# The expert stage unrolled on a ring of 12 weight buffers, with the second matrices' refills issued from ScalarE's queue

**Profile.** How to read it: one execution, slowest core, us unless ns; L and a number is a source line. 1 busy time by engine, 2 the same in 40 slices (tenths; PEclk the granted TensorE clock), 3 DMA queues, 4 the chain that set the end, 5 groups by cost and what they waited for, 6 DMA issues and landing times. The chain is left out here.

```text
span 1783.1 us, 19166 instructions
## 1 busy us (share of the span) xinstructions
PE 952.8 (53%) x5772; PEld 663.3 (37%) x5772; DVE 1033.4 (58%) x2454; ACT 684.2 (38%) x1196; POOL 51.8 (3%) x64
## 2 busy tenths in 40 slices
PE   2477968877687836841111124444334444313978
PEld 2245546544333425630000023333333333213766
DVE  5354333200000025659989989999699999773211
ACT  1112222100000002334060089999699999101222
POOL 6400000000000000000000000000000000000000
PEclk9989955688888867875555555555555555555989
DMA  9200000299989510000000000000000000001520
GB/s 217 73 1 1 0 1 1 64 252 264 262 236 253 156 18 0 0 1 1 0 0 0 0 1 1 1 1 1 3 1 1 1 1 1 1 0 30 150 72 24
DMA packets 81471, 93.09 MB, mean 52 GB/s; under 512 B 5603, under 2 KB 67101, under 8 KB 81390
## 3 DMA queue, kind: packets, MB, share of 16 engines
q1 hardware_dynamic: 79726, 90.96, 19.8%
q0 software_dynamic: 1664, 1.18, 0.4%
HBM read 89.69 MB, written 2.44 MB: 52 GB/s over the span
## 5 line engine op out<-in xcount | busy, mean ns | idle before, releaser
L1507 PE MATMUL psum<-qk_int 32*111 32x333 bf16 x576 | 76.2, 518 | 468.6 <-DVE smin L1419 162.4
L1507 PEld LDWEIGHTS psum<-qk_int 32*111 32x111 bf16 x576 | 27.0, 164 | 506.3 <-issue 276.5
L1609 DVE SCALAR_TENSOR_TENSOR e<-e,qa,pw 111x333 f32<-111x333 f32 x288 | 145.3, 559 | 3.6 <-ACT e L1697 3.6
L1689 ACT ACTIVATE w<-psum,shc,qa 111x333 uint16<-111x333 f32 x252 | 137.1, 617 | 15.2 <-PE psum L1507 15.2
L1708 ACT ACTIVATE sm<-e,lsum 111x333 uint16<-111x333 f32 x288 | 141.3, 563 | 2.3
L1418 DVE TENSOR_REDUCE smax<-psum 111x1332 f32 x72 | 110.3, 1532 | 12.3 <-PE psum L1507 12.3
L1031 DVE COPY gT<-psum 128x384 f32<-128x384 f32 x32 | 16.3, 552 | 169.1 <-PE psum L1060 169.0
L1419 DVE TENSOR_REDUCE smin<-psum 111x1332 f32 x72 | 110.2, 1531 | 0.0
L1697 ACT ACTIVATE e<-r,qa 111x1332 f32<-111x1332 uint16 x72 | 101.2, 1406 | 11.8 <-DVE r L1598 11.8
L1070 PE MATMUL psum<-w2b,gT 128*32 128x192 f32 x768 | 98.0, 328 | 13.1 <-DVE gT L1031 13.1
L1742 PE MATMUL psum<-ident,sf 111*111 111x111 f16 x864 | 97.4, 302 | 9.2 <-DVE sf L1627 9.2
(11 more groups left out here) (324 smaller groups left out, 1859.2 us busy)
## 6 DMA issues: line engine op xcount, KB each, us to landing
w1b<-in_w SPq DMA_DIRECT2D x64, 576.0 KB
w2b<-in_w SPq DMA_DIRECT2D x64, 576.0 KB, 8.4
r_w<-in_W SPq DMA_DIRECT2D x16, 576.0 KB
out<-r_out SPq DMA_DIRECT2D x8, 249.8 KB
w1b<-in_b SPq DMA_DIRECT2D x64, 3.0 KB
g<-in_x,idx POOLq DMA_INDIRECT x50, 4.9
r_b<-in_B SPq DMA_DIRECT2D x8, 83.2 KB
h<-in_txt SPq DMA_DIRECT2D x4, 115.5 KB
```

The source lines that it names most:

```text
L1507: mm = pe.matmul(P[0:TP, bank + r, 0:T], qi[32 * r:32 * r + 32, u, g, TP * t:TP * t + TP], qi[32 * r:32 * r + 32, u, HG + g, 0:T], start=T ...
L1609: ins = dve.scalar_tensor_tensor(out=e[:, g % 2, hh, :], in0=e[:, g % 2, hh, :], scalar=qa[0:TP, 16:17], in1=pw[:, hh, :], op0=ALU.add, op ...
L1689: ins = act.activation(w[:, g % 2, hh, :], P[0:TP, hh, 0:T], ACT.Identity, bias=shc[:, 4 * g + hh:4 * g + hh + 1], scale=qa[0:TP, 4:5])
```

**Starting point.**

| | us |
|---|---|
| median of three runs | 1803.96 (1802.08 to 1805.26) |
| profiled execution, its span | 1783.1 |
| PE busy | 952.8 (53%) |
| PEld busy | 663.3 (37%) |
| VectorE busy | 1033.4 (58%) |
| ScalarE busy | 684.2 (38%) |
| mean DMA rate over the span | 52 GB/s |

**Task.**

```python
def _L0_ffn_ref(x, phi, scale, w1, b1, w2, b2):          # x: 8 x 333 x 192
    xn = _l2norm(x, axis=2)
    phin = scale * _l2norm(phi, axis=0)                  # 192 x 64 x 1
    logits = jnp.einsum('bmd,dnp->bmnp', xn, phin)
    d = jax.nn.softmax(logits, axis=1)
    c = jax.nn.softmax(logits.reshape(b_, m_, n_ * p_), axis=-1).reshape(b_, m_, n_, p_)
    xs = jnp.einsum('bmd,bmnp->bnpd', xn, d)
    h = jax.nn.gelu(jnp.einsum('bnpd,ndh->bnph', xs, w1) + b1[None, :, None, :], approximate=False)
    ys = jnp.einsum('bnph,nhd->bnpd', h, w2) + b2[None, :, None, :]
    y = jnp.einsum('bnpd,bmnp->bmd', ys, c)
    return y
...
h = h + _L0_ffn_ref(_layernorm(h, axis=-1), ...)         # w1: 64 x 192 x 768, w2: 64 x 768 x 192, float32
```

**Change tried.** There are twelve slots. Experts 0 to 7 are loaded by `tokens` as before, 8 to 11 by SyncE in `attention0`, in the place of freed tiles. Each partition of a first matrix now takes two neighbouring rows of it, and of a second matrix six, so that the piece in DRAM for a partition is contiguous; the reading of features in `dispatch` and of hidden units in GELU's output follows that order. The expert stage is one block of 16 groups of four experts without loop or barrier. Within a group the matmuls go round the four experts, instead of expert after expert. SyncE issues the refills of the first matrices, ScalarE those of the second ones and, per group, four stores of the outputs from SBUF into the SBUF tile that `combine` reads. `combine` is one block over eight images, without copies of its operands.

```diff
+RING = 12
-        w1b = se("w1b", [H2 + 1, WBUF, 2, HID])
-        w2b = se("w2b", [128, WBUF, HJ, C])
-            src = a["w1"][bass.ds(n, 1), :, :].rearrange("e (k p) f -> p (e k) f", k=2)
-            src = a["w2"][bass.ds(n, 1), :, :].rearrange("e (j p) c -> p (e j) c", j=HJ)
+        first_slots = [se("w1b", [H2 + 1, WBUF, 2, HID])]
+        second_slots = [se("w2b", [128, WBUF, HJ, C])]
+        def load_first(eng, e):
+            to, src = slot_of(first_slots, e), a["w1"][e].rearrange("(p k) f -> p k f", k=2)
+            eng.dma_start(to[0:H2, :, :], src).then_inc(wload[e % RING], 16)
+            eng.dma_start(to[H2:H2 + 1, 0, :], a["b1"][e:e + 1, :]).then_inc(wload[e % RING], 16)
+        def load_second(eng, e):
+            src = a["w2"][e].rearrange("(p j) c -> p j c", j=HJ)
+            eng.dma_start(slot_of(second_slots, e), src).then_inc(wload2[e % RING], 16)
...
+        first_slots.append(se("w1x", [H2 + 1, RING - WBUF, 2, HID]))
+        second_slots.append(se("w2x", [128, RING - WBUF, HJ, C]))
...  # attention0, SyncE
+                for e in range(WBUF, RING):
+                    m["load_first"](sp, e)
+                for e in range(WBUF, RING):
+                    m["load_second"](sp, e)
...  # experts
-        with nc.Fori(0, NE // WBUF - 1) as i:
-            one_pass(i, True)
-        one_pass(NE // WBUF - 1, False)
...
             @block.sync
             def _(sp):
-                for e in range(4):
-                    sp.dma_start(slots[:, B * e:B * e + B, :].rearrange("q b c -> b q c"),
-                                 yq[32 * e:32 * e + B, :, :]).then_inc(s["st"], 16)
-                sp.wait_ge(s["st"], 64)
+                for q in range(QN):
+                    more = [e + RING for e in range(4 * q, 4 * q + 4) if e + RING < NE]
+                    if more:
+                        sp.wait_ge(s["h"], 8 * q + 8)
+                    for e in more:
+                        m["load_first"](sp, e)
+            @block.scalar
+            def _(act):
...
+                for q in range(QN):
+                    for c in range(2):
+                        act.wait_ge(s["h"], 8 * q + 4 * c + 4)
+                        if q >= 2 and c == 0:
+                            act.wait_ge(s["tr"], 2 * (q - 1))
+                        act.activation(g[:, q % 2, :, 64 * c:64 * c + 64],
+                                       P[:, 2 * (q % 2) + c, 0:HH].rearrange("n (p j) -> n j p", j=HJ),
+                                       ACT.Gelu).then_inc(s["g"], 1)
+                    if q + 2 < QN:
+                        slot_inputs(q + 2)
+                    act.wait_ge(s["yb"], q + 1)
+                    for r in range(4):
+                        act.dma_start(ys[4 * q + r:4 * q + r + 1, :, :], yq[32 * r:32 * r + B, q % 2, :]
+                                      ).then_inc(s[f"st{q % 2}"], 16)
+                    for e in range(4 * q + RING, min(4 * q + 4 + RING, NE)):
+                        m["load_second"](act, e)
+            @block.tensor
+            def _(pe):
+                def first(q):
...
+                    for c in range(2):
+                        for k in range(2):
+                            rows = H2 + 1 - k
+                            for r in range(4):
+                                w = slot_of(m["first_slots"], 4 * q + r)
+                                mm = pe.matmul(P[32 * r:32 * r + 32, 2 * (q % 2) + c, 0:HH],
+                                               xs[0:rows, k, 4 * (q % 2) + r, :], w[0:rows, k, HH * c:HH * c + HH],
+                                               start=(k == 0), stop=(k == 1))
...
+                def second(q):
...
+                    for j in range(HJ):
+                        for r in range(4):
+                            w = slot_of(m["second_slots"], 4 * q + r)
+                            mm = pe.matmul(P[32 * r:32 * r + 32, 6 + q % 2, 0:C], gT[:, j, 32 * r:32 * r + 32],
+                                           w[:, j, :], start=(j == 0), stop=(j == HJ - 1))
...
+                for q in range(QN):
+                    first(q)
+                    turn(q)
+                    second(q)
...  # combine
-                    act.activation(cb[:, :, :], cT[:, bass.ds(UN * i, UN), :], ACT.Copy).then_inc(s["c"], 1)
-                    act.activation(yp[:, :, :], ys[:, bass.ds(UN * i, UN), :], ACT.Copy).then_inc(s["c"], 1)
+                for u in range(B):
...
+                        mm = pe.matmul(P[0:TP, 2 * (u % 4) + t // 2, C * (t % 2):C * (t % 2) + C],
+                                       cT[:, u, TP * t:TP * t + TP], ys[:, u, :], start=True, stop=True)
```

More of the change, by code:

```diff
@@ L54, in stage @@
 def stage(nc, stack, name, names):
-    for again in ("", "2"):
+    for again in ("", "2", "3", "4"):
         sems = {n: stack.enter_context(nc.semaphore(f"{name}{again}_{n}")) for n in names.split()}
@@ L105, in build @@
         ones = sb("ones", [128, 128])
-        cur = sb("cur", [TP, NT, 2])
-        xn = sb("xn", [TP, NT, C])
-        xT = sb("xT", [H2, 2, T])
         st6 = sb("st6", [TP, 4 * NT, 6])
         agg = sb("agg", [TP, 4 * NT, 2])
-        wload2 = [ctx.enter_context(nc.semaphore(f"wload2_{e}")) for e in range(WBUF)]
-        wload = [ctx.enter_context(nc.semaphore(f"wload{e}")) for e in range(WBUF)]
+        wload2 = [ctx.enter_context(nc.semaphore(f"wload2_{e}")) for e in range(RING)]
+        wload = [ctx.enter_context(nc.semaphore(f"wload{e}")) for e in range(RING)]
         s_const = ctx.enter_context(nc.semaphore("s_const"))
@@ L130, in se, with slot_of @@
             return sb(name, shape, dt, early)
[L132 to L144 removed]
+        first_slots = [se("w1b", [H2 + 1, WBUF, 2, HID])]
+        second_slots = [se("w2b", [128, WBUF, HJ, C])]
+        def slot_of(slots, e):
+            at = e % RING
+            return slots[at // WBUF][:, at % WBUF]
+        def load_first(eng, e):
[5 more added lines that the diff above has]
+            eng.dma_start(slot_of(second_slots, e), src).then_inc(wload2[e % RING], 16)
         wqkvT = se("wqkvT", [H2 + 1, 2, 3 * C])
@@ L152, in build @@
         m = {
-            "h": h, "P": P, "ident": ident, "ones": ones, "xn": xn, "xT": xT, "cur": cur, "st6": st6, "agg": agg,
+            "h": h, "P": P, "ident": ident, "ones": ones, "st6": st6, "agg": agg,
             "mv": mv, "lnp": lnp, "tmp24": tmp24, "gathers": gathers, "s_const": s_const, "wload": wload,
-            "ln_stage": ln_stage, "whole_stage": whole_stage, "w1b": w1b, "w2b": w2b, "load_first": load_first, "load_second": load_second, "wload2": wload2,
+            "ln_stage": ln_stage, "whole_stage": whole_stage, "first_slots": first_slots, "second_slots": second_slots, "slot_of": slot_of,
+            "load_first": load_first, "load_second": load_second, "wload2": wload2,
             "wqkvT": wqkvT, "wprojT": wprojT, "phi": phi, "scale": scale,
@@ L459, in ln_factors @@
     reset(nc, s)
[L462 to L484, removed]
 def normed_tiles(dve, m, s, i, u, un, fac, xn):
@@ L552, in _ @@
                 dve.wait_ge(s["one"], 2)
+            @block.sync
+            def _(sp):
+                for e in range(WBUF, RING):
+                    m["load_first"](sp, e)
+                for e in range(WBUF, RING):
+                    m["load_second"](sp, e)
             @block.gpsimd
@@ L766, in soft_mixture @@
 def soft_mixture(nc, a, m):
-    h, P, ident, ones, xn, xT = m["h"], m["P"], m["ident"], m["ones"], m["xn"], m["xT"]
-    phi, scale, b2a = m["phi"], m["scale"], m["b2a"]
+    phi, scale = m["phi"], m["scale"]
     with ExitStack() as ctx:
@@ L775, in soft_mixture @@
         xsT = sb("xsT", [H2, 2, NE * B])
-        slots = nc.dram_tensor("slots", [NE // 4, 4 * B, C], F32).ap()
+        ys = sb("ys", [NE, B, C])
         cT = sb("cT", [NE, B, T])
@@ L781, in soft_mixture @@
         load_table(nc, TABLE_GELU)
-        experts(nc, m, xsT, slots)
-        combine(nc, m, slots, cT)
+        experts(nc, m, xsT, ys)
+        combine(nc, m, ys, cT)
 def slot_factors(nc, m, phi, scale, phin):
@@ L959, in slot_inputs @@
                             for t in range(NT):
-                                mm = pe.matmul(P[0:H2, 6, k * NE:(k + 1) * NE], xn[:, u % 3, t, H2 * k:H2 * k + H2],
+                                feature = xn[:, u % 3, t, :].rearrange("p (a k) -> p k a", k=2)[:, k, :]
+                                mm = pe.matmul(P[0:H2, 6, k * NE:(k + 1) * NE], feature,
                                                d[:, t, :], start=(t == 0), stop=(t == NT - 1))
@@ L973, in dispatch, with experts @@
             reset(nc, s)
-def experts(nc, m, xsT, slots):
-    P, ident, w1b, w2b, wload, wload2 = (m[n] for n in "P ident w1b w2b wload wload2".split())
-    QN = WBUF // 4
+def experts(nc, m, xsT, ys):
+    P, ident, wload, wload2, slot_of = (m[n] for n in "P ident wload wload2 slot_of".split())
+    QN = NE // 4
     HH = HID // 2
@@ L987, in sb @@
             return ctx.enter_context(nc.sbuf_tensor(name, shape, dt))
```

(170 more changed lines are left out.)

3 lines of the change are left out of this document (1 added, 2 removed).

**Outcome.** The edit saved 3.6% of the run time.

The changed kernel takes 1734.55 us (median of four, 1727.88 to 1739.33), the kernel before 1804.61 us in the same comparison: a ratio of 0.9644, interval 0.9576 to 0.9713, 70 us less. The forecast was 1722 us, 1688 to 1755.

A forecast was written before the change was run, and what follows sets the result against it. The prediction took weight transfers to bound the expert stage, with TensorE close behind. Savings of about 62 us there, 14 in the combine and 6 elsewhere gave 1804 - 82 = 1722 us, between 1688 and 1755.

The forecast's parts named there:

- 82 us: Whole kernel: the total saving forecast, about 62 us in the expert stage, 14 in the combine and 6 elsewhere.
- 52 experts, 6.5 passes of 34 us = 221 us: Expert stage: weight transfers for the 52 streamed experts take 221 us, without a drain between passes.
- 3.5 us a pass: Expert stage before: the drain at a pass's edge makes a pass take 37.5 us instead of 34.
- TensorE has a similar bound, 14.3 us a group: Expert stage: matmuls, transposes, copies and hand-overs take 14.3 us per group of four, times 16 = 229 us.
- only as a chance: Expert stage: overlapping matmuls of four column groups, or larger packets, could bring the kernel to 1690 us.
- two close bounds: Expert stage: the transfer bound of 236 us and TensorE's 229 us together add a little, giving 242 us with last stores.
- About 10 us of work: End of the expert stage: work following the last second matrices, about 10 us, included in the 236 us.
- 3 for the last stores: End of the expert stage: the last output stores take 3 us, included in the 242 us.
- saves 14: Combine: losing its copies and barriers takes it from 36 us to about 22.
- Earlier prefetch and smaller items: 6 us: Earlier prefetch and smaller items, place not given: a further saving of 6 us.
- Four second matrices and four stores on ScalarE would hold the next GELU back; fewer and longer pieces make this unlikely: Expert stage: risk of some 6 us in each of 16 groups, 96 us, giving about 1815 us; slower overall 0.03.

The follow-up runs named there:

- second profile: The kernel before, unchanged, profiled once more: span 1797.2 us, median time 1801.48 us, ratio 0.9985 to the executions beside it.
- first profile: The profile of the unchanged kernel before that was shown ahead of the prediction: span 1783.1 us.

**Why the time fell by 70 us, and where the forecast was off.**

The main cause: the expert stage is bound by weight transfers as long as they run, before and after, and the change streams fewer bytes, leaves less work behind the last transfer and drops the outputs' trip through DRAM. The stage fell from 305.2 to 254.7 us, the combine from 36.2 to 19.8; those two make 66.9 of the 68.3 us between the profiled spans.

The stage falls into four parts, by the DMA packets and the instructions in the traces; the middle column is the changed kernel with eight buffers instead of twelve:

| part of the expert stage, us | before, second profile | eight buffers | after |
|---|---|---|---|
| first expert matmul to the first refill | 6.5 | 6.4 | 6.4 |
| refilling, first transfer to last | 258.1 (66.2 MB) | 254.1 (66.2 MB) | 232.7 (61.5 MB) |
| last transfer to the last output copy | 25.3 | 7.0 | 10.4 |
| last output copy to the bias addition | 15.2 | 5.2 | 5.2 |
| sum | 305.2 | 272.7 | 254.7 |

So of the 50.5 us, 25.4 lie in the refilling, 14.9 behind the last transfer and 10.0 in the trip. With eight buffers the kernel took 1751.6 us and its stage 18.0 us more than with twelve: four experts, 4.72 MB, which twelve buffers let it load in an earlier, idle stretch; at 266 GB/s they would take 17.7.

The other 32.5 us are between the eight buffers and the kernel before, which stream the same bytes. Going without the edges of a pass is little of it. Before, the DMA share fell to about a half for 5 us at an edge (0.46 from 380 to 385 us, 0.50 from 415 to 420 in its first profile), yet without edges the refilling is only 4.0 us shorter: its rate is lower than that of one kind after the other, 261 against 277 GB/s (an estimate from 241 and 327). Most of it, 18.3 us, lies behind the last transfer. Before, the last pass of eight experts begins at 617.0 us, 5 us before the last transfer lands, so that nearly all its work stands behind it, as this window of the second profile shows (TensorE busy for 19.2 of 20 us, DMA share 0.05):

```profile
620.00:640.00 20.00, 19.21 (x120) 9.41 (x116) 1.40 (x4) 1.74 (x4) 0.00 (x0) 0.93 0.05 15
```

In a ring of groups the last transfer is followed by one or two groups. The order of the matmuls adds to that: with the old order of experts 22.5 us instead of 10.4 lie behind the last transfer. No run took the edges, the trip through DRAM or the combine's part away alone.

That transfers bind was shown twice. With second matrices issued from SyncE, TensorE itself waited 99 us for transfers and the time stayed at 1741 us (1731 to 1756). With the same bytes of the first matrices spread over 128 partitions instead of 96 (the first layer then reads other elements, in matmuls of the same shapes), the rate rose from 266 to 383 GB/s over 140 us, 395 over 60 of them, and the time fell to 1674.8 us.

The forecast of 1722 us lay 12.6 us below 1734.6: the direction and the binding resource were right, the saving was put too high by 12 of 82 us. Point by point:

- "52 experts, 6.5 passes of 34 us = 221 us": the mis-sized term. The refilling took 232 us. The 34 us added up each kind at its own rate, 241 and 327 GB/s, a mean of 277; with both kinds in flight from two queues the mean was 266. So streaming without edges gained 4.0 us over all seven refillings of before, where the forecast counted 3.5 us a pass.
- What the forecast did not ask is why the two kinds differed. It is the 96 partitions: alone in flight the first matrices moved 246 to 250 GB/s to 96 partitions and 361 to 128; with both kinds writing 128 the mix moved 395. The Trainium skill, page "SBUF — State Buffer", section "Door 1: The DMA port swizzle", says that DMA bandwidth depends on how many of 16 ports the partitions reach, and that partitions 0 to 63 lie on the eight even ports, 64 to 127 on the odd ones. By that rule 96 partitions load the even ports twice as much as the odd ones, and the rate would be 0.75 of the full one, an estimate. This case agrees in the direction, and the measurement is lower: 250 of 361 is 0.69.
- "TensorE has a similar bound, 14.3 us a group": wrong. Without transfers two groups follow each other in 8.0 and 9.3 us, because neighbouring matmuls write different groups of 32 columns: the second layer of four experts takes 2.2 to 4.1 us instead of 6.1. The forecast named this only as a chance. With the old order of experts the kernel took 1747.9 us, 13 us more, its expert stage 24 us more: of some 4 us in each of 16 groups the larger part was hidden behind the transfers. The 6 us that the forecast added for two close bounds thus had no ground, and by luck they made up for half of the 12 us by which the refilling was put too short. The Trainium skill, page "TensorEngine Tiling (Array Packing)", section "Available Configurations", lists four tiles of 128x32 in the array. The trace has matmuls on four such groups of columns, and they overlap: 48 of them in 3.6 us where they took 6.1.
- "About 10 us of work" behind the last second matrices and 3 for the last stores: 15.6 us measured.
- The combine, "saves 14": 16.4 us measured.
- "Earlier prefetch and smaller items: 6 us": not seen. Everything outside the expert stage and the combine was 1.4 us shorter between the two executions compared, while the start of the expert stage alone differs by 18 us between two executions of the kernel before.
- "Four second matrices and four stores on ScalarE would hold the next GELU back; fewer and longer pieces make this unlikely": the mechanism is real. With the pieces as short as before and ScalarE issuing, four second matrices took 7.5 to 13 us in all groups but the last, the DMA engines ran dry between the early groups, and the kernel took 1774.9 us, 40 us of the gain lost. With the same short pieces issued from SyncE it took 1748.8 us. So the long pieces pay where ScalarE issues them; where SyncE does, no gain was measured: long pieces gave 1741.2 us and short ones 1748.8, with ranges that overlap (1731 to 1756 and 1734 to 1750).

Not settled: whether ScalarE's queue gains anything over SyncE's with long pieces. 1734.6 against 1741.2 us are not told apart, and the stages of 254.7 and 267.9 us are one execution each. Nor was it tried why two kinds in flight mix to 266 GB/s; two queues are not the reason, as from SyncE alone it was 252.

**What to carry to other kernels.**

When a stage's DMA share is 1, read the rate of each kind of transfer in a stretch where it is alone in flight: a kind that is slower at the same share (here 250 against 353 GB/s) names the next gain, and here it was the destination's 96 partitions, not the pieces' length or the queue: before, with both kinds issued from SyncE, the one with the shorter pieces was the faster (768 bytes at 327 GB/s, 3,072 bytes at 241). Look also at what stands behind the last transfer: it was 40 us before and 16 after, nearly as much of the gain as the refilling itself. An engine that computes should issue transfers of few pieces only, since whatever it issues stands in front of its next instruction; an engine with nothing else to do can take its time, as SyncE did with 13 to 14.6 us for four short-pieced matrices. Before charging a stage to a change, profile the old kernel twice.

**What was not expected of the hardware.**

- A transfer of the same 589,824 bytes to 96 partitions ran at 246 to 250 GB/s, to 128 partitions at 361, and the mix at 395 GB/s once both kinds wrote 128 partitions, all at a DMA share of about 1: the share does not tell whether the engines move or wait.
- Matmuls of 128x32 by 192 columns in float32 that go round four column groups take 2.2 us for 48 at a granted clock of 1.00, in sequence 6.1 us at the same clock; changing the group after every two matmuls was enough for the first layer (5.35 and 5.37 us for 32 at 0.50).
- The granted clock of the stages ahead of the experts differed between executions of one kernel (0.73 and 0.68 from 80 to 340 us), and the next stage started 18 us later in the second. That the clock alone did it is not shown: with eight buffers it was 0.79 there, and the start later still, at 359.0 us.
